# A bias addition on GpSimd that waits for VectorE's passes over the diagonal

### What does this kernel compute?

```python
def layer(h, params):
    wl, b_l, ws, b_s, wr, b_r, g, beta = params
    u = jnp.einsum('bid,bjd->bij', h, h) / temper
    a = jax.nn.softmax(u, axis=-1)
    delta = a * adjacency_matrix
    attn = delta / (jnp.sum(delta, axis=-1, keepdims=True) + 1e-10)
    hl = h @ wl.T + b_l
    hs = h @ ws.T + b_s
    hr = h @ wr.T + b_r
    diag_a = jnp.diagonal(attn, axis1=1, axis2=2)
    ctx = (jnp.einsum('bij,bjd->bid', attn * upper, hl) + diag_a[..., None] * hs
           + jnp.einsum('bij,bjd->bid', attn * lower, hr))
    ...
x = _layernorm(x + _L2_gnn_ref(x, adj, ...), axis=-1)
```

### What does the change do?

The last pass of `S.diag` raises a semaphore of its own, `g_diag`, in place of VectorE's general counter, and VectorE waits on it as it did on the counter. GpSimd's `hr.bias` waits for `g_diag` of the same sub-layer and pair, ahead of its wait for the copy from PSUM. The general counter has two steps fewer in a turn.

```diff
-VECTOR_LINKS = 32
+VECTOR_LINKS = 30
...
         g_negmax = signal("g_negmax", {"L2": {"0": "S0.max", "1": "S1.max"}})
+        g_diag = signal("g_diag", {"L2": {"0": "S0.diag", "1": "S1.diag"}})
...
                     dve.scalar_tensor_tensor(g_small[:, 52:54], g_small[:, 50:52], 1e-12, g_small[:, 50:52],
-                                             ALU.mult, ALU.mult).then_inc(vector_link, 1)
-                    dve.wait_ge(vector_link, linked(turn))
+                                             ALU.mult, ALU.mult).then_inc(g_diag.sem, 1)
+                    dve.wait_ge(g_diag.sem, g_diag.at(kind, l, turn))
...
                 elif part == "bias":
+
+                    pool.wait_ge(g_diag.sem, g_diag.at(kind, l, turn))
                     pool.wait_ge(ps.reader(kind, job), ps.read_by["S"].at(kind, job, turn))
```

### What did one profiled run look like?

One profiled execution on the slowest core, in us unless ns is written; L12 is line 12 of the kernel. 1 busy time (PEld: TensorE's weight loads), 2 busy tenths in 40 slices (PEclk: granted clock), 3 DMA queues, 4 the chain that ended last, 5 costly groups with the idle time before them and its releaser, 6 DMA issues.

```text
span 3441.8 us, 74991 instructions
## 1 busy us (share of the span) xinstructions
PE 3046.7 (89%) x27392; PEld 2312.3 (67%) x27392; DVE 2595.8 (75%) x5398; ACT 1641.9 (48%) x3413; POOL 670.0 (19%) x654
## 2 busy tenths in 40 slices
PE   3589999999989999999999989999998999999974
PEld 2466676776767776667677767676766767767753
DVE  4467787777778778778878878777877877777763
ACT  3234554554454555445455445455545545444542
POOL 0112222112122112222211212211222211121210
PEclk7899999999999999999999999999999999999986
DMA  6011111111111111111111111111111111111100
GB/s 183 25 27 43 41 38 39 41 40 32 46 37 35 42 42 34 41 41 37 40 42 37 35 46 37 35 41 43 32 42 42 35 42 41 36 36 46 31 24 23
DMA packets 244253, 142.12 MB, mean 41 GB/s; under 512 B 29312, under 2 KB 243840, under 8 KB 243840
## 3 DMA queue, kind: packets, MB, share of 16 engines
q1 hardware_dynamic: 243840, 136.70, 15.0%
HBM read 48.50 MB, written 12.58 MB: 18 GB/s over the span
## 4 chain that ended last, share of the span: by engine, by line
PE 73%; DVE 15%; issue 5%; ACT 4%; DMA 1%; SPq 1%; DVEq 1%; POOL 0%; ACTq 0%; POOLq 0%
PE ps L542 54%; PE ps L671 6%; PE ps L720 4%; PE ps L569 3%; PE ps L660 2%; DVE sc L1148 2%; PE ps L712 2%; DVE L_small L1087 2%; ACT h_s L825 1%; DVE expu L1085 1%; DVE L_ht_lo L962 1%; DVE L_small L1091 1%; DVE h_s L1108 1%; PE ps L736 1%; PE ps L734 1%
## 5 line engine op out<-in xcount | busy, mean ns | idle before, releaser
L542 PE MATMUL ps<-w_hi,L_ht_hi 128*128 128x384 f16 x1536 | 505.0, 329 | 29.0 <-issue 27.3
L542 PE MATMUL ps<-w_lo,L_ht_hi 128*128 128x384 f16 x1536 | 504.5, 328 | 0.0
L542 PE MATMUL ps<-w_hi,L_ht_lo 128*128 128x384 f16 x1536 | 504.2, 328 | 0.0
L860 ACT ACTIVATE sc<-sc,L_neg_max 128x128 f32<-128x128 f32 x1536 | 471.3, 390 | 65.4 <-DVE L_neg_max L1135 65.4
L1283 POOL TENSOR_TENSOR L_small<-L_small,neg_half 128x2 f32<-128x2 f32 x192 | 144.6, 753 | 1487.4 <-DVE L_small L1203 816.8
L720 PE MATMUL ps<-ident,sc 128*128 128x128 f32 x1536 | 226.8, 295 | 157.2 <-DVE h_s L1108 132.5
L542 PE MATMUL ps<-a_ht_hi,w_hi 128*128 128x256 f16 x1152 | 316.8, 275 | 7.3 <-DVE a_ht_lo L955 4.7
L542 PE MATMUL ps<-L_ht_hi,w_hi 128*128 128x256 f16 x1152 | 317.9, 276 | 5.4 <-DVE L_ht_lo L962 3.5
L542 PE MATMUL ps<-L_ht_lo,w_hi 128*128 128x256 f16 x1152 | 317.6, 276 | 0.0
L542 PE MATMUL ps<-L_ht_hi,w_lo 128*128 128x256 f16 x1152 | 317.3, 275 | 0.0
L542 PE MATMUL ps<-a_ht_lo,w_hi 128*128 128x256 f16 x1152 | 316.4, 275 | 0.0
(11 more groups left out here) (146 smaller groups left out, 7877.1 us busy)
## 6 DMA issues: line engine op xcount, KB each, us to landing
stack_q<-qk_hi SPq DMA_DIRECT2D x512, 48.0 KB, 2.0
stack_k<-qk_hi SPq DMA_DIRECT2D x512, 48.0 KB, 2.0
adj<-adj SPq DMA_DIRECT2D x128, 128.0 KB, 2.2
x<-x SPq DMA_DIRECT2D x32, 384.0 KB, 3.2
stack_k<-qk_lo SPq DMA_DIRECT2D x256, 48.0 KB, 2.0
stack_q<-qk_lo SPq DMA_DIRECT2D x256, 48.0 KB, 2.0
out<-x SPq DMA_DIRECT2D x32, 384.0 KB, 2.5
adjt<-adj_t SPq DMA_DIRECT2D x32, 128.0 KB, 2.2
```

Of the source, the lines that this page charges most:

```text
L542: mm = pe.matmul(tile, a(k), b(k), start=(k == 0 and n == 0), stop=(k == C - 1 and n == 2))
L860: e = act.activation(sc[:, b % 2, h, :], sc[:, b % 2, h, :], ACT.Exp, bias=neg_max[kind][:, b, h:h + 1])
```

### How fast was the old version?

| | |
|---|---|
| median of 3 runs | 3441.31 us (3439.71 to 3443.63) |
| profiled execution, its time / span | 3443.6 us / 3441.8 us |
| TensorE busy | 3046.7 us (89%) |
| VectorE busy | 2595.8 us (75%) |
| ScalarE busy | 1641.9 us (48%) |
| GpSimd busy | 670.0 us (19%) |
| chain that ended last, by engine | TensorE 73%, VectorE 15%, issue 5%, ScalarE 4% |
| L1087 (x64), min/median/max | 150/160/1752 ns |
| L1091 (x64), min/median/max | 160/161/1724 ns |
| L1085 (x128), min/median/max | 278/286/1885 ns |

### What happened to the run time?

Change in run time: -3.0%.

| | before | after |
|---|---|---|
| median of 4 runs each | 3440.51 us | 3338.91 us (3332.41 to 3339.59) |
| ratio | | 0.970 (95% interval 0.9686 to 0.9715) |
| span of the profiled execution | 3441.8 us | 3330.7 us |
| TensorE busy / not busy | 3046.7 / 395.1 us | 3007.3 / 323.4 us |
| VectorE busy | 2595.8 us | 2520.3 us |

The kernel is 102 us faster; 81 us were forecast. Its median lies at the lower end of the predicted range (3338 us); by the ratio it would take 0.970 x 3440.51 = 3337 us, just under it. The profiled execution of after is the fastest of its four runs, 6.5 us under their median, and that of before the slowest of its four, 3.1 us over theirs; so its span is 111.1 us under that of before. Of these, 71.7 us are time in which TensorE was not busy (395.1 to 323.4), and 39.4 us are busy time, although TensorE executes the same 27392 products.

A forecast was written before the change was run, and what follows sets the result against it. TensorE was taken to be held up by VectorE, waiting for the hs copy (132.5 us in all). Removing 92 us, less some ten lost elsewhere, gave 3360 us, between 3338 and 3411 us.

The forecast's parts named there:

- What the change removes: VectorE's diagonal passes standing still while GpSimd adds, ahead of the hs copy: 92 us, 2.9 us in each of 32 turns.
- the three lines of the diagonal: VectorE's diagonal step, busy 59.3, 35.3 and 54.3 us; undisturbed 10.2, 10.2 and 36.6 us; differences 49 + 25 + 18 us.
- the pass over 128 columns: One of VectorE's three diagonal lines: busy 54.3 us, 36.6 us at its undisturbed 0.286 us, so 18 us taken away.
- What the change adds: VectorE's next pass after the diagonal may stand still for one addition: 1.9 us a turn, about 60 us; expected to slip in first mostly.
- some ten: Allowance in us for what is lost elsewhere, taken off the 92 us before they reach the kernel's end.
- The delay of the addition itself: GpSimd's later hr addition stays hidden, since the biased hr is needed only some 7 us after the diagonal.
- What reaches the end: TensorE's wait for the hs copy, 4.4 us, exceeds the 2.9 us removed, so most arrives: 92 us less some ten.
- The way to a slower kernel: VectorE's next pass stands still behind both additions, 3.7 us in 32 turns: 118 us for 92, 3467 us; slower: chance 0.03.

### Why was the prediction right in its direction and too small?

The main cause of the 102 us is that VectorE's passes over the diagonal no longer stand still while GpSimd adds, and TensorE, which waits for the copy of hs behind them, gets both its waiting time and part of its clock back. TensorE's wait for that copy fell from 132.5 to 59.3 us, and the four groups of matmuls behind it were busy for 554.6 us in place of 594.8; 73 and 40 us make 113, and the span between the two profiled executions fell by 111.1 us. That the wait in the first sub-layer does it was shown by leaving it to the second alone: 3445 us against 3439. That the additions themselves are the cause was shown by cutting them to one column without any new wait: 3299 us.

**What the change removes: right.** The prediction took 92 us from the three lines of the diagonal; they lost 96.6 us. The rest is the pass over 128 columns: it counted 36.6 us for 128 undisturbed passes, but they overlap a little and were busy for 32.0 us. VectorE's passes with all operands in SBUF were stretched up to the end of an addition, while the copy of hs from PSUM took 0.94 to 0.96 us in all 64 of its passes, before and after, also with an addition beside it. The Trainium skill, "SBUF — State Buffer", "Who interferes with whom", states that a VectorE instruction with two SBUF inputs contends with a GpSimd instruction that reads SBUF, that the issue order decides which of the two is blocked, and that a VectorE instruction with at most one SBUF input does not contend outside its 2-port performance modes. The times beside the additions agree, and so do the turns of the changed kernel in which 0.04 us decided who went first. A short GpSimd power does not: two VectorE passes with both inputs in SBUF ran within its recorded 0.80 us in their usual 0.29 us each, so here the rule is borne out for the long additions alone.

**What the change adds: named, but set to almost nothing.** The next pass of VectorE, F.shift over two columns, was expected to slip in ahead of the addition in most turns. It did so in little more than half; in 14 turns, every second one of the loop, it stood still, for 22.6 us in all, where the prediction left "some ten" for all losses. In one of the loop body's two copies the trace shows a register operation of VectorE between the two passes, and GpSimd starts sooner (0.08 us behind the diagonal, for 0.16 us in the other copy), so that GpSimd comes first by 0.04 us; which of the two is the reason was not tried. With the addition made to wait for F.shift as well, the kernel took 3306.6 us. The delay of the addition itself stayed hidden, as predicted, but not by much: the matmuls that wait for the biased hr started 2.6 to 5.5 us after the diagonal, not some 7, and in every second turn 0.6 us after the addition had ended.

**What reaches the end: the step that failed.** The prediction said that TensorE's wait is longer than what is taken away, so that the 92 us reach the end "less some ten lost elsewhere". It so treated a microsecond of TensorE's waiting as worth a microsecond at most, and put TensorE's clock at nothing without a reason. A microsecond was worth more: behind each gap of 4.4 us TensorE ran at half its clock for three to six microseconds, and the shorter gaps gave 39.4 us of its busy time back. With the gap filled by useless products, and VectorE's passes stretched as before, the kernel took 3387 us in place of 3439, so some 53 us of the old time were the clock alone. Without this term the sum is 96.6 - 22.6 = 74 us, which TensorE's wait bears out (73.2 us); with it the sum is 113 us, near the 111.1 us of the two spans. The forecast of 81 us came as near as it did by luck: the loss at F.shift was set too low, and the gain of the clock was left out.

**The way to a slower kernel** that the prediction named needed F.shift to stand still behind both additions. It never stood still for more than one (1.77 us at most): it went as the first addition ended.

**What stays open** is when the clock falls. The length of the gap alone does not decide it. With the addition behind F.shift, TensorE stood for 1.31 us in every second turn of the loop and for 1.20 us in the others: the clock fell to 0.50 behind 11 of the 14 longer gaps, stayed at 1.00 behind three of the same length, and fell behind none of the shorter. With the gap filled by products, 1.37 to 1.45 us were left, and the clock fell behind none of them. What else decides was not tried. So the 22 us of clock that were expected of the run with the addition behind F.shift did not come: it gained 29 us over the changed kernel, and between the two profiled executions TensorE lost 25.0 us of idle time and 5.2 us of busy time.

### What carries over to other kernels?

When a very short pass of VectorE has a long maximum beside a short median, look for what GpSimd was doing at that moment: here a pass of 0.16 us took 1.75 us because an addition was running whose result was needed only some five microseconds after its end. An engine that is 19% busy can thus lengthen the critical path, and here such an addition was better started when VectorE's next pass read PSUM. And price a gap of TensorE by the windows behind it, not by its length alone: here a gap of 4.4 us carried some 1.7 us more (53 us over 32 turns) in work at half the clock.

### What was not expected of the hardware?

The race between two engines that are released by the same event was decided by hundredths of a microsecond, and the same way in every second turn: GpSimd started 0.08 us after VectorE's pass in one copy of the loop body and 0.16 us after it in the other, VectorE's own next pass 0.12 and 0.03 us after it. A short pass of GpSimd did not hold VectorE up: in the run with the additions cut to one column, a GpSimd power on two columns was recorded from 1639.19 to 1639.99 us, and two VectorE passes over 128 columns with both inputs in SBUF, from 1639.36 and from 1639.69, ran within it in 0.29 us each, as they do elsewhere. Spans on GpSimd are rough in the profile, so that its exact end is not known.
